# A graph network on one core: DMAs of 53 and 103 rows issued as a multiple of sixteen and a remainder

## The chip, the cores and the metric

The kernel runs on one core of one Trainium2 chip. What is measured is the time of the device in microseconds (us), from a program of some 51,000 instructions on five engines: TensorE (PE), VectorE (DVE), ScalarE (ACT), GpSimd (POOL) and SyncE (SP). SP, ACT and POOL issue DMAs, and sixteen DMA engines carry them out. A "DMA share" of 1.00 in the profile means that all sixteen are busy, and 0.06 is one of sixteen.

## The reference

Four graph layers run over N = 3125 nodes of D = 128 features and E = 53125 edges that are sorted by their target. All four read the same edge fields: source, target, a type of 16, a type of 4, and two weights.

```python
h = relu(layernorm(x)); x = x + L0(h)     # mean of the neighbours, linear, layer norm
h = relu(layernorm(x)); x = x + L1(h)     # two spline convolutions
h = relu(layernorm(x)); x = x + L2(h)     # a small network per relation type (4), then a network per node
h = relu(layernorm(x)); x = x + L3(h)     # three times, l = 0, 1, 2:
    ht    = einsum('nd,rdo->nro', h, W_rel[l])            # 16 relation products of each node
    h_rel = segment_sum(ht[src, etype], dst) + h @ W_loop[l] + b_rel[l]
    z     = (h @ W_gat[l]) ; el, er = per-head scores of z
    alpha = softmax over the edges of a target of leaky_relu(el[src] + er[dst])
    h_gat = segment_sum(alpha * z[src], dst) + b_gat[l]
    h     = relu(concat(h_rel, h_gat) @ W_fuse + b_fuse)  # gated where l == 0
```

## The kernel before

**Tiling.** A tile is P = 128 nodes, one on each partition. 3125 nodes are 24 full tiles and one of 53 nodes, NTABLE = 25 in all. Edges come in groups of GE = 512. 53125 edges are 103 full groups and one of 389, NG = 104 in all. Group g of an edge field is row g of an on-chip array (`erow_i` for the four integer fields, `erow_w` for the two weights).

**Stages.** The program is a chain of phases: load, span, deal, edge, norm, mean, two spline passes (the second is `message_pass`), relation, and the attention layers att0, att1 and att2. Each phase ends in a barrier of all engines (`all_engine_barrier` of `Phase`, L89), and nothing of the next phase is issued ahead of it. A phase may also hold a second part for unusual edge lists, behind a test of the flag `wide` (L131).

**load_phase.** ACT issues the weights (list `plain`, L238) and SP the list `after_zero` (L232), in order: `x` in two DMAs, eight weight slices `wr`, and for each edge field one DMA of 103 rows x 512 elements and one of the single last row. All of them count on one semaphore `loaded`, for whose full count SP and PE wait, so the last load ends the phase.

**Tables.** For each attention layer a table `g_table` in HBM holds, for every node, sixteen rows of ROW = 2 x 128 + 4 = 260 floats: 16 x 260 x 4 = 16,640 bytes for one node. The table of layer 0 is written in `relation_pass` by SP (L1370), those of layers 1 and 2 in att0 and att1 by ACT (`keep_scores`, L1809). A tile is built in one of two staging buffers (called `rel_st` and `acc`, or `att_st` and `x` in the profile), and one DMA takes it out: 128 rows of 16,640 bytes for a full tile (2080 KB), 53 rows (861.2 KB) for the last. The semaphores `stored_row[0]` and `stored_row[1]` count the stores of each buffer. The engines wait for them before they write a buffer again, and at the end of the phase. Behind each tile's rows SP also stores 128 rows of 24 bytes of scores in `er_table` (L1372, L1558), and counts them on `stored_e`. The last tile is the last work of its phase in all three.

The attention layer reads its table by indirect DMAs (L1538) that POOL issues, from the first instruction after the barrier on.

Of the kernel before, what the change touches and what calls it, by code (L numbers as in the profile page):

```python
# [17 lines left out]
P = 128  # L18
# [6 lines left out]
N = 3125  # L25
# [4 lines left out]
NTABLE = -(-N // P)  # L30
TPG = 4
GE = TPG * P
# [6 lines left out]
R4, R16 = 4, 16  # L39
# [7 lines left out]
PARTS = 3  # L47
PAD_NODE = 4000
DEEP = 3
BUFS = 8  # L50
HOTS = 4
SUMS = 2
# [85 lines left out]
def parts(n, per_turn, got, extra_got, counts):  # L138

    out, first = [], 0  # L140
    for extra, sems, stop in ((False, got, NG // per_turn), (True, extra_got, GR // per_turn)):
        out.append(Part(n, first, stop, sems, counts[extra], extra))
        counts[extra] += (stop - first) * 16 * TPG
        first = stop
    return out
# [14 lines left out]

def load_phase(nc, n, a):

    with Phase(nc, "load") as ph:
# [3 lines left out]
        wagg = ph.sb("wagg", [P, 2 * D])  # L169
        wt = ph.ps("wt", [P, 3, D])  # L170
        full, rest = NG - 1, E - (NG - 1) * GE
        xt, xr = N // P, N % P

        def col(v):
# [39 lines left out]
            after_zero.append((n.wr3[half, r, :], a["L2_gnn_Wr3"][r]))  # L214
        for k, name in enumerate(("src", "dst", "edge_type_16", "edge_type_4")):
            after_zero += [
                (n.erow_i[0:full, k, :], a[name][0:full * GE].rearrange("(g e) -> g e", e=GE)),
                (n.erow_i[full:full + 1, k, 0:rest], a[name][full * GE:E].rearrange("(g e) -> g e", g=1)),
            ]
        w0, w1 = a["edge_weight"], a["edge_weight1"].rearrange("e o -> (e o)")  # L220
        for k, w in enumerate((w0, w1)):
            after_zero += [
                (n.erow_w[0:full, k, :], w[0:full * GE].rearrange("(g e) -> g e", e=GE)),
                (n.erow_w[full:full + 1, k, 0:rest], w[full * GE:E].rearrange("(g e) -> g e", g=1)),
            ]

# [394 lines left out]
class Groups:  # L621
# [4 lines left out]
    def __init__(self, ph, nc, n, table, idx, width, mode):  # L626
        self.nc, self.n, self.table, self.idx, self.mode = nc, n, table, idx, mode
        self.regions, self.feats = {"degree": 2, "spline": 2, "plain": 1}[mode], min(width, D)
        self.parts = parts(n, BUFS, n.got, n.extra_got, n.got_counts)
        self.used, self.added, self.cleared = ph.sem("used"), ph.sem("added"), ph.sem("cleared")  # L630
        self.hot = ph.sem("hot")
        self.g = ph.sb("g", [P, BUFS, TPG, width])
        self.oh = ph.sb("oh", [P, HOTS, TPG, 2 if mode == "spline" else 1, WIN])
# [7 lines left out]
    def gather(self, pool, g):  # L641
        b, part = g % BUFS, self.part_of(g)
        if g >= BUFS:
            pool.wait_ge(self.used, g - BUFS + 1)
        for j in range(TPG):
            t = g * TPG + j
            pool.indirect_dma_start(self.g[:, b, j, :], None, self.table,  # L647
                                    bass.IndirectOffsetOnAxis(ap=self.idx[:, t:t + 1], axis=0)).then_inc(part.got[b], 16)
# [21 lines left out]
    def multiply(self, pe, g):  # L670
        b, k, s, part, mode = g % BUFS, g % HOTS, g % SUMS, self.part_of(g), self.mode
        part.arrived(pe, b, g // BUFS)
# [481 lines left out]
def relation_pass(nc, n, m_table, w_rel, table, er_table, x, x_next, ht, ht_next):  # L1154
# [15 lines left out]
    with Phase(nc, "rel") as ph:  # L1170
        e = Groups(ph, nc, n, m_table, n.c_i4, HID, "plain")
# [8 lines left out]
        stored_row = [ph.sem(f"stored_row{k}") for k in range(2)]  # L1180
# [5 lines left out]
        st = [ph.sb("st", [P, R16, ROW]), spare.rearrange("p (r c) -> p r c", c=ROW)]  # L1186
# [5 lines left out]
        halves = [ps[:, 2 * k:2 * k + 2, :].rearrange("p b (r o) -> p (b r) o", o=D) for k in range(2)]  # L1192
        orders = list(zip(e.parts, (main, extra)))

        def rows_of(t):
            full = min(P, N - t * P)
            return table[t * P * R16:(t * P + full) * R16].rearrange("(p r) c -> p (r c)", r=R16), full

        def free_row(eng, k):
            if k >= 2:  # L1200
                eng.wait_ge(stored_row[k % 2], 16 * (k // 2))

        with nc.Block() as block:
            @block.gpsimd
            def _(pool):
                e.gathers(pool)
# [146 lines left out]
            @block.sync  # L1353
            def _(sp):
                times = Counts()
                sp.dma_start(wrel[:, :, :], w_rel.rearrange("r c o -> c r o")).then_inc(loaded, 16)
                out_e, other_e = (tab.rearrange("(t p) c -> p t c", p=P) for tab in er_table)
                sp.wait_ge(parted, 1)
                for pad in (out_e, other_e):
                    sp.dma_start(pad[:, NTABLE:NT, :], er_parts[:, NTABLE:NT, :, :].rearrange("p t h k -> p t (h k)")).then_inc(stored_e, 16)  # L1360
                for part, order in orders:
                    with part.only(sp):
                        for kind, q in order:
                            if kind == "tile":
                                i = times.next(kind)
                                tab, full = rows_of(q)
                                sp.wait_ge(took_a, i + 1)
                                sp.wait_ge(took_b, i + 1)
                                sp.wait_ge(spread, i + 1)
                                sp.dma_start(tab, st[i % 2][0:full, :, :].rearrange("p r c -> p (r c)")).then_inc(stored_row[i % 2], 16)  # L1370
                                sp.wait_ge(parted, i + 2)
                                sp.dma_start(out_e[:, q, :], er_parts[:, q, :, :].rearrange("p h k -> p (h k)")).then_inc(stored_e, 16)  # L1372
                        n_tiles = times.of["tile"]
                        sp.wait_ge(stored_row[0], 16 * (-(-n_tiles // 2)))
                        sp.wait_ge(stored_row[1], 16 * (n_tiles // 2))
                        sp.wait_ge(stored_e, 16 * (2 + n_tiles))


# [47 lines left out]
def attend_layer(nc, n, l, table, er_table, table_next, er_next, flag_table, x_table, w_rel, ht, ht_next, out):  # L1426
# [17 lines left out]
    with Phase(nc, f"att{l}") as ph:  # L1444
# [12 lines left out]
        g = ph.sb("g", [P, 2 * RING, TPG, ROW])  # L1457
# [34 lines left out]
        def steps(part, step, finish, drain):  # L1492

            for st in range(part.first * 2, part.stop * 2):
                step(st // 2, st % 2, st == part.first * 2, st == part.stop * 2 - 1)
            finish(part.stop - 1, 1)
            for kind, q in redo if part.extra else tail:
                drain(kind, q)
# [11 lines left out]
        stored_row = [ph.sem(f"stored_row{k}") for k in range(2)]  # L1510
# [7 lines left out]
        else:  # L1518
            wrel, wz = ph.sb("wrel", [P, R16, D]), ph.sb("wz", [P, D + 2 * H])
            st = [ph.sb("st", [P, R16, ROW]), n.x[:, :].rearrange("p (r c) -> p r c", c=ROW)]  # L1520
            er_new, er_rest = ph.sb("er_new", [P, H]), ph.sb("er_rest", [P, H])
            er_parts = ph.sb("er_parts", [P, H, PARTS], BF16)

        def rows_of(t):
            full = min(P, N - t * P)
            return table_next[t * P * R16:(t * P + full) * R16].rearrange("(p r) c -> p (r c)", r=R16), full

        with nc.Block() as block:
            @block.gpsimd
# [218 lines left out]
            def _(act):  # L1748
                times = Counts()
# [39 lines left out]
                def keep_quarter(t, u):  # L1789
                    i = times.next("tile") if u == 0 else times.of["tile"] - 1  # L1790
                    if u == 0:
                        if i == 1 and l == 0:
                            act.wait_ge(x_moved, 16)
                        if i >= 2:
                            act.wait_ge(stored_row[i % 2], 16 * (i // 2))
                    act.wait_ge(made, 5 * i + u + 1)
                    nc.scalar.copy(st[i % 2][:, 4 * u:4 * u + 4, 0:D], fb[:, u % 2, :].rearrange("p (r o) -> p r o", o=D)).then_inc(took, 1)

                def keep_scores(t):
                    i = times.of["tile"] - 1  # L1800
                    tab, full = rows_of(t)
                    act.wait_ge(made, 5 * i + 5)
                    nc.scalar.copy(st[i % 2][:, :, D:ROW], fb[:, 0, 0:D + H].unsqueeze(1).to_broadcast([P, R16, D + H])).then_inc(rows_ready, 1)
                    if i:
                        act.wait_ge(parted_er, i)
                    nc.scalar.copy(er_new[:, :], fb[:, 0, D + H:D + 2 * H]).then_inc(took, 1)
                    act.wait_ge(took, 5 * i + 4)
                    act.wait_ge(rows_ready, i + 1)
                    act.dma_start(tab, st[i % 2][0:full, :, :].rearrange("p r c -> p (r c)")).then_inc(stored_row[i % 2], 16)  # L1809

                def node(kind, q):
                    if kind == "fuse":
# [25 lines left out]
                for part in both:  # L1838
                    with part.only(act):
                        look_up(part.first, 0, [])  # L1840
                        steps(part, step, lambda i, p: None, node)
                        if not last:
                            for k in range(2):
                                act.wait_ge(stored_row[k], 16 * ((times.of["tile"] + 1 - k) // 2))

            @block.vector
            def _(dve):
# [264 lines left out]
```

## Time and profile before

| | us |
|---|---|
| median of 3 runs | 4321.77 (4316.73 to 4327.12) |
| the profiled execution, its own time | 4321.64 |
| its span, from the first to the last instruction | 4319.9 |
| POOL busy | 2786.9 (65%) |
| PE busy | 2707.6 (63%) |
| DVE busy | 2286.1 (53%) |
| ACT busy | 866.7 (20%) |

The span is 1.7 us shorter than the execution's own time. No engine is busy for more than two thirds of the span. A stage is best read through three views: the waits in it (who waited for whom, total, times, longest), the timeline of the engine that issues its DMAs, and the windows (busy time of each engine in a stretch, the granted clock of TensorE, the share of the DMA engines and GB/s).

### The profile page before, as it was taken

To read this page: it belongs to the slowest core of one execution; us is meant where nothing else is said; L and a number is where in the kernel's file an instruction comes from. 1 tells how busy PE (TensorE), PEld (TensorE's weight loads), DVE (VectorE), ACT (ScalarE), POOL (GpSimd) and SP (SyncE) were. 2 spreads that over 40 slices of the span, in tenths; PEclk is the share of its full clock that TensorE was granted. 3 is DMA by queue.
4 is the path that set the end of the run, shared out by engine and by line. 5 is a ranking of instruction groups with operands and counts; after the bars stand their busy time and mean duration, and the time that the engine had idled before them with its cause. 6 is when DMAs were issued, how large, how long until landed. Compare 5 with 4: busy or idle time off the path is not lost. (4 is left out here: it accounts for less than half of the span.)

```text
span 4319.9 us, 51342 instructions
## 1 busy us (share of the span) xinstructions
PE 2707.6 (63%) x15601; PEld 2090.5 (48%) x15601; DVE 2286.1 (53%) x5882; ACT 866.7 (20%) x1429; POOL 2786.9 (65%) x2930
## 2 busy tenths in 40 slices
PE   0565564566656666456664578887378887277776
PEld 0455553444434544334442466664366665166665
DVE  2333334444445545223342677874477776278776
ACT  0000000000000010011121224444124444222221
POOL 0677775777767777477771777770577773377773
PEclk9778786777778788667676789999689999678888
DMA  2211211112112122124343446665345664344442
GB/s 69 59 55 55 58 57 41 55 56 58 56 46 58 57 58 62 37 82 129 106 168 112 132 110 193 203 202 199 91 109 184 202 201 175 138 111 111 109 113 65
DMA packets 211989, 451.67 MB, mean 105 GB/s; under 512 B 110273, under 2 KB 130289, under 8 KB 202043
## 3 DMA queue, kind: packets, MB, share of 16 engines
q0 software_dynamic: 113152, 261.74, 22.4%
q10 hardware_dynamic: 14748, 106.26, 6.3%
q1 hardware_dynamic: 83774, 79.92, 5.5%
q8 instruction: 142, 2.33, 0.2%
q14 instruction: 173, 1.42, 0.1%
HBM read 277.80 MB, written 169.90 MB: 104 GB/s over the span
## 5 line engine op out<-in xcount | busy, mean ns | idle before, releaser
L1538 POOL DMA_INDIRECT att_g<-g_table,c_i x1248 | 1205.1, 966 | 767.8 <-issue 370.0
L647 POOL DMA_INDIRECT conv_g<-h_table,c_src x832 | 788.9, 948 | 300.0 <-issue 238.4
L680 PE MATMUL conv_sums<-conv_oh,conv_g 128*128 128x256 f32 x1664 | 563.3, 498 | 405.0 <-DMA conv_g<-h_table,c_src 376.9
L680 PEld LDWEIGHTS conv_sums<-conv_oh,conv_g 128*128 128x128 f32 x1664 | 389.2, 245 | 575.4 <-DMA conv_g<-h_table,c_src 481.4
L1603 PE MATMUL att_ps<-att_oh,att_g 128*128 128x128 f32 x2496 | 606.5, 328 | 59.6 <-DVE acc L1872 43.1
L1604 PE MATMUL att_ps<-att_oh,att_g 128*128 128x128 f32 x2496 | 528.8, 297 | 0.0
L647 POOL DMA_INDIRECT mean_g<-h_table,c_src x416 | 395.7, 951 | 173.7 <-issue 165.7
L1603 PEld LDWEIGHTS att_ps<-att_oh,att_g 128*128 128x128 f32 x2496 | 434.1, 214 | 143.2 <-issue 118.0
L647 POOL DMA_INDIRECT rel_g<-m_table,c_i x416 | 394.2, 948 | 163.8 <-issue 162.6
L1604 PEld LDWEIGHTS att_ps<-att_oh,att_g 128*128 128x128 f32 x2496 | 426.8, 214 | 0.0
L682 PE MATMUL mean_sums<-mean_oh,mean_g 128*128 128x128 f32 x832 | 221.9, 359 | 219.1 <-DMA mean_g<-h_table,c_src 208.6
L694 DVE TENSOR_TENSOR acc<-acc,conv_sums 128x256 f32 x208 | 87.3, 420 | 466.3 <-PE conv_sums L680 466.3
L682 PE MATMUL rel_sums<-rel_oh,rel_g 128*64 128x128 f32 x832 | 173.0, 379 | 227.0 <-DMA rel_g<-m_table,c_i 174.9
L1605 PE MATMUL att_ps<-att_ohb,att_exd 128*128 128x128 bf16 x1248 | 289.8, 232 | 0.0
L682 PEld LDWEIGHTS mean_sums<-mean_oh,mean_g 128*128 128x128 f32 x832 | 171.1, 255 | 243.1 <-DMA mean_g<-h_table,c_src 232.3
L667 DVE TENSOR_SCALAR conv_oh<-conv_iota,c_dstl,c_u 128x128 f32<-128x128 f32 x832 | 282.8, 401 | 0.5
L682 PEld LDWEIGHTS rel_sums<-rel_oh,rel_g 128*64 128x64 f32 x832 | 140.8, 197 | 263.5 <-DMA rel_g<-m_table,c_i 197.5
L694 DVE TENSOR_TENSOR acc<-acc,mean_sums 128x256 f32 x104 | 43.9, 422 | 349.0 <-PE mean_sums L684 348.7
L1877 DVE TENSOR_TENSOR att_g<-att_g,att_ps_w 128x512 f32<-128x512 f32 x312 | 214.0, 686 | 8.5 <-PE att_ps_w L1647 7.7
L1756 ACT COPY att_oht<-att_ps_turn 128x512 bf16<-128x512 bf16 x312 | 182.8, 586 | 158.4 <-PE att_ps_turn L1615 158.3
L684 PE MATMUL mean_sums<-mean_oh,ones 128*128 128x128 f32 x832 | 211.4, 347 | 0.0
L1760 ACT CAST att_ohb<-att_oh 128x512 bf16<-128x512 f32 x312 | 192.0, 621 | 74.6 <-DVE att_oh L1855 73.1
(319 smaller groups left out, 4246.8 us busy)
## 6 DMA issues: line engine op xcount, KB each, us to landing
g_table<-att_st ACTq DMA_DIRECT2D x24, 2080.0 KB
g_table<-x ACTq DMA_DIRECT2D x24, 2080.0 KB
g_table<-rel_st SPq DMA_DIRECT2D x12, 2080.0 KB
g_table<-acc SPq DMA_DIRECT2D x12, 2080.0 KB, 8.5
att_g<-g_table,c_i POOLq DMA_INDIRECT x1248
conv_g<-h_table,c_src POOLq DMA_INDIRECT x832, 2.5
mean_g<-h_table,c_src POOLq DMA_INDIRECT x416, 2.5
rel_g<-m_table,c_i POOLq DMA_INDIRECT x416, 2.4
```

The source lines that it names most:

```text
L647: pool.indirect_dma_start(self.g[:, b, j, :], None, self.table, bass.IndirectOffsetOnAxis(ap=self.idx[:, t:t + 1], axis=0)).then_inc(part. ...
L667: v.tensor_scalar(self.oh[:, k, j, 1, :], self.iota, self.n.c_dstl[:, t:t + 1], self.n.c_u[:, t:t + 1], ALU.is_equal, ALU.mult)
L680: ins = mm(self.ps[:, s, 0:2 * WIN], self.g[:, b, j, :], self.oh[:, k, j, :, :].rearrange("p a w -> p (a w)"), start=first, stop=last)
L682: ins = mm(self.ps[0:self.feats, s, 0:WIN], self.g[:, b, j, :], self.oh[:, k, j, 0, :], start=first, stop=last, skip_group_check=True)
L684: ins = mm(self.ps[:, s, WIN:2 * WIN], self.n.ones[:, :], self.oh[:, k, j, 0, :], start=False, stop=last, skip_group_check=True)
L1538: pool.indirect_dma_start(g[:, k, j, :], None, table, bass.IndirectOffsetOnAxis(ap=n.c_i16[:, t:t + 1], axis=0)).then_inc(part.got[k], 16)
L1603: nc.tensor.matmul(ps[:, s % SUMS, 0:WIN], g[:, k, j, 0:D], oh[:, k, j, :], start=j == 0, stop=j == TPG - 1, skip_group_check=True)
L1604: nc.tensor.matmul(ps[:, s % SUMS, WIN:2 * WIN], g[:, k, j, D:2 * D], oh[:, k, j, :], start=False, stop=j == TPG - 1, skip_group_check=True)
L1605: mm = nc.tensor.matmul(ps[:, s % SUMS, 2 * WIN:3 * WIN], exd[:, p, s, j, :, :].rearrange("p h d -> p (h d)"), ohb[:, k, j, :], start=Fals ...
L1756: nc.scalar.copy(oht[:, s, :, :], ps_t[:, :, :]).then_inc(hot_t, 1)
L1760: nc.scalar.copy(ohb[:, RING * p + s, :, :], oh[:, RING * p + s, :, :]).then_inc(half_hot, 1)
L1877: v.tensor_tensor(z, z, w, ALU.mult).then_inc(scaled, 1)
```

## The change

`even_parts(t)` returns the row ranges of tile t: (0, 128) for a full tile, and (0, 48), (48, 53) for the last. `rows_of` gives the rows of the table for such a range. The store of a tile is now a loop over the ranges. In `load_phase` each load of 103 rows becomes one of 96 and one of 7. `stored_of(k, count)` gives the semaphore's value after `count` tiles, with one more store for the last tile. Loads and stores of other shapes stay as they are: `x`'s 53 rows of 512 bytes, the output's last 53 rows, and the single last row of each edge field.

```diff
+QUEUES = 16
+def even_parts(t):
+
+    full = min(P, N - t * P)
+    even = full // QUEUES * QUEUES
+    return [(0, even)] + ([(even, full)] if even < full else [])
+
+
+def rows_of(table, t, lo, hi):
+
+    return table[(t * P + lo) * R16:(t * P + hi) * R16].rearrange("(p r) c -> p (r c)", r=R16)
...
+        even = full // QUEUES * QUEUES
...
-                (n.erow_i[0:full, k, :], a[name][0:full * GE].rearrange("(g e) -> g e", e=GE)),
+                (n.erow_i[0:even, k, :], a[name][0:even * GE].rearrange("(g e) -> g e", e=GE)),
+                (n.erow_i[even:full, k, :], a[name][even * GE:full * GE].rearrange("(g e) -> g e", e=GE)),
...
-                (n.erow_w[0:full, k, :], w[0:full * GE].rearrange("(g e) -> g e", e=GE)),
+                (n.erow_w[0:even, k, :], w[0:even * GE].rearrange("(g e) -> g e", e=GE)),
+                (n.erow_w[even:full, k, :], w[even * GE:full * GE].rearrange("(g e) -> g e", e=GE)),
...
+        def stored_of(k, count):
+
+            return 16 * ((count + 1 - k) // 2 + sum(1 for i in range(NTABLE - 1, count, NTABLE) if i % 2 == k))
...
-                eng.wait_ge(stored_row[k % 2], 16 * (k // 2))
+                eng.wait_ge(stored_row[k % 2], stored_of(k % 2, k - 1))
...
-                                sp.dma_start(tab, st[i % 2][0:full, :, :].rearrange("p r c -> p (r c)")).then_inc(stored_row[i % 2], 16)
+                                for lo, hi in even_parts(q):
+                                    sp.dma_start(rows_of(table, q, lo, hi), st[i % 2][lo:hi, :, :].rearrange("p r c -> p (r c)")).then_inc(stored_row[i % 2], 16)
...
-                    act.dma_start(tab, st[i % 2][0:full, :, :].rearrange("p r c -> p (r c)")).then_inc(stored_row[i % 2], 16)
+                    for lo, hi in even_parts(t):
+                        act.dma_start(rows_of(table_next, t, lo, hi), st[i % 2][lo:hi, :, :].rearrange("p r c -> p (r c)")).then_inc(stored_row[i % 2], 16)
```

SP's queue in the load phase, before: the loads of the first two edge fields, each as partitions x elements.

```order
L232 DMA erow_i<-in_src_dram 103x512
L232 DMA erow_i<-in_src_dram 1x389
L232 DMA erow_i<-in_dst_dram 103x512
L232 DMA erow_i<-in_dst_dram 1x389
L232 DMA erow_i<-in_edge_type_16_dram 103x512
```

The same place in the changed kernel:

```order
L248 DMA erow_i<-in_src_dram 96x512
L248 DMA erow_i<-in_src_dram 7x512
L248 DMA erow_i<-in_src_dram 1x389
L248 DMA erow_i<-in_dst_dram 96x512
L248 DMA erow_i<-in_dst_dram 7x512
```

Each of the six fields now takes three DMAs in the place of two, and nothing changes its place.

ACT's queue at the end of att0, before: the last two tiles, whose staging buffers are `x` and `att0_st`.

```order
L1809 DMA g_table1<-x 128x4160
L1797 COPY att0_st<-att0_fb 128x4x128 x4
L1803 COPY att0_st<-att0_fb 128x16x132
L1806 COPY att0_er_new<-att0_fb 128x4
L1809 DMA g_table1<-att0_st 53x4160
L131 TENSOR_LOAD wide
```

The same place in the changed kernel:

```order
L1825 DMA g_table1<-x 128x4160
L1813 COPY att0_st<-att0_fb 128x4x128 x4
L1818 COPY att0_st<-att0_fb 128x16x132
L1821 COPY att0_er_new<-att0_fb 128x4
L1825 DMA g_table1<-att0_st 48x4160
L1825 DMA g_table1<-att0_st 5x4160
L132 TENSOR_LOAD wide
```

One DMA is added behind the copies of the last tile. It is the same in att1, and on SP at the end of the relation pass.

## Rows read from the trace of the kernel before

**Rows 1.** Waits, 0 to 100 us: engine, line, releaser: us, times, longest.

```profile
PE load_wt L284 <- DMA erow_w<-in_edge_weight_dram: 76.7, 1, 76.7
ACT wagg_t L240 <- PE load_wt L285: 54.8, 1, 54.8
```

**Rows 2.** Timeline of SP's queue, load phase: start, us, line, DMA, count.

```profile
20.84 3.72 SPq L232 DMA_DIRECT2D erow_i<-in_src_dram  x2
24.61 8.98 SPq L232 DMA_DIRECT2D erow_i<-in_dst_dram  x2
...
50.39 17.39 SPq L232 DMA_DIRECT2D erow_w<-in_edge_weight_dram  x4
```

**Rows 3.** Line L232: durations of one issue, ns min/median/max, first and last start.

```profile
L232 SPq DMA_DIRECT2D wr<-in_L_gnn_Wr_dram x8: 596/597/2322, 14.0 to 20.2; - x8
L232 SPq DMA_DIRECT2D erow_i<-in_edge_type_dram x4: 246/4145/8063, 33.6 to 42.3; - x4
```

**Rows 4.** Windows, load phase: busy by engine, PEclk, DMA share, GB/s.

```profile
10.00:20.00 10.00, 0.00 (x0) 0.00 (x0) 0.00 (x0) 0.00 (x0) 0.00 (x0) 1.00 0.97 241
20.00:25.00 5.00, 0.00 (x0) 0.00 (x0) 0.00 (x0) 1.28 (x1) 0.00 (x0) 1.00 0.69 142
...
25.00:67.00 42.00, 0.00 (x0) 0.00 (x0) 0.00 (x0) 0.00 (x0) 0.00 (x0) 1.00 0.07 25
```

**Rows 5.** DMA issues: count, KB each, median us to landing where it is known.

```profile
g_table<-att_st ACTq DMA_DIRECT2D x2, 861.2 KB
...
x_table<-x SPq DMA_DIRECT2D x1, 1664.0 KB, 6.7
...
h_table<-acc SPq DMA_DIRECT2D x6, 256.0 KB, 2.3
...
flag_table<-edge_rb SPq DMA_DIRECT2D x4, 256.0 KB, 3.0
...
h_table<-conv_h SPq DMA_DIRECT2D x1, 128.0 KB, 1.8
```

**Rows 6.** Timeline of SP's queue, end of the relation pass.

```profile
2340.84 0.29 SPq L1370 DMA_DIRECT2D g_table<-rel_st  x1
2341.18 0.35 SPq L1372 DMA_DIRECT2D er_table<-rel_er_parts  x1
2377.37 0.34 SPq L1569 DMA_DIRECT2D x_table<-x  x1
```

**Rows 7.** Waits of SP's queue, 2330 to 2380 us.

```profile
SPq L1376 <- DMA er_table<-rel_er_parts: 33.7, 1, 33.7
```

**Rows 8.** Windows, end of the relation pass.

```profile
2330.00:2332.00 2.00, 2.00 (x6) 0.95 (x5) 0.54 (x4) 1.75 (x1) 0.00 (x0) 1.00 0.94 399
2336.00:2338.00 2.00, 0.00 (x0) 0.00 (x0) 1.64 (x3) 1.01 (x1) 0.00 (x0) 0.55 0.93 399
...
2344.00:2372.00 28.00, 0.00 (x0) 0.00 (x0) 0.00 (x0) 0.00 (x0) 0.00 (x0) 0.50 0.06 27
```

**Rows 9.** Line L1370: table stores of the relation pass, and time to landing.

```profile
L1370 SPq DMA_DIRECT2D g_table<-rel_st x13: 288/327/327, 1908.7 to 2340.8; - x13
L1370 SPq DMA_DIRECT2D g_table<-acc x12: 326/327/327, 1927.0 to 2331.8; - x12
...
DMA to landing us min/median/max: 6.8/8.5/9.6
```

**Rows 10.** Timeline of ACT, end of att0 and start of att1.

```profile
3020.15 0.48 ACTq L1809 DMA_DIRECT2D g_table<-att_st  x1
3058.75 2.98 ACT L1835 ACTIVATE acc<-ones 128x3328 f32<-128x3328 f32 x1 [38.62 <-PEq L89]
```

**Rows 11.** Line L131 (test of `wide`), 3000 to 3070 us.

```profile
L131 SPq TENSOR_LOAD <-wide x1: 276/276/276, 3031.6 to 3031.6; - x1
...
L131 ACTq TENSOR_LOAD <-wide x1: 460/460/460, 3054.4 to 3054.4; - x1
...
L131 ACTq COMPARE_BRANCH  x1: 50/50/50, 3055.1 to 3055.1; - x1
```

**Rows 12.** Timeline of ACT, end of att1 and start of att2.

```profile
3695.93 0.47 ACTq L1809 DMA_DIRECT2D g_table<-att_st  x1
3734.50 2.98 ACT L1835 ACTIVATE acc<-ones 128x3328 f32<-128x3328 f32 x1 [38.59 <-PEq L89]
```

**Rows 13.** Waits of SP's queue, 3000 to 3070 us.

```profile
SPq L131 <- DMA er_table<-att_er_parts: 10.1, 1, 10.1
```

More of the change, by code:

```diff
@@ L1193, in relation_pass @@
         orders = list(zip(e.parts, (main, extra)))
-        def rows_of(t):
-            full = min(P, N - t * P)
-            return table[t * P * R16:(t * P + full) * R16].rearrange("(p r) c -> p (r c)", r=R16), full
+        def stored_of(k, count):
+            return 16 * ((count + 1 - k) // 2 + sum(1 for i in range(NTABLE - 1, count, NTABLE) if i % 2 == k))
         def free_row(eng, k):
             if k >= 2:
-                eng.wait_ge(stored_row[k % 2], 16 * (k // 2))
+                eng.wait_ge(stored_row[k % 2], stored_of(k % 2, k - 1))
         with nc.Block() as block:
@@ L1365, in _ @@
                                 i = times.next(kind)
-                                tab, full = rows_of(q)
                                 sp.wait_ge(took_a, i + 1)
@@ L1373, in _ @@
                         n_tiles = times.of["tile"]
-                        sp.wait_ge(stored_row[0], 16 * (-(-n_tiles // 2)))
-                        sp.wait_ge(stored_row[1], 16 * (n_tiles // 2))
+                        for k in range(2):
+                            sp.wait_ge(stored_row[k], stored_of(k, n_tiles))
                         sp.wait_ge(stored_e, 16 * (2 + n_tiles))
@@ L1522, in attend_layer, with stored_of @@
             er_parts = ph.sb("er_parts", [P, H, PARTS], BF16)
-        def rows_of(t):
-            full = min(P, N - t * P)
-            return table_next[t * P * R16:(t * P + full) * R16].rearrange("(p r) c -> p (r c)", r=R16), full
+        def stored_of(k, count):
+            return 16 * ((count + 1 - k) // 2 + sum(1 for i in range(NTABLE - 1, count, NTABLE) if i % 2 == k))
         with nc.Block() as block:
@@ L1794, in keep_quarter @@
                         if i >= 2:
-                            act.wait_ge(stored_row[i % 2], 16 * (i // 2))
+                            act.wait_ge(stored_row[i % 2], stored_of(i % 2, i - 1))
                     act.wait_ge(made, 5 * i + u + 1)
@@ L1800, in keep_scores @@
                     i = times.of["tile"] - 1
-                    tab, full = rows_of(t)
                     act.wait_ge(made, 5 * i + 5)
@@ L1843, in _ @@
                             for k in range(2):
-                                act.wait_ge(stored_row[k], 16 * ((times.of["tile"] + 1 - k) // 2))
+                                act.wait_ge(stored_row[k], stored_of(k, times.of["tile"]))
             @block.vector
```

## The prediction

> **What bounds the kernel now.** The average over the span tells little: no engine is busy for two thirds of it. So I looked at the stretches in which nothing computes, and asked which DMA ends each. I read the waits first, then the timeline of the queue that issues, then the windows for the DMA share.
>
> In the load phase PE does nothing until 76.7 us, and what releases it is a load of edge weights [rows 1]. ACT stands 54.8 us behind it. SP's queue shows why: from 20.84 us on only the loads of the six edge fields are left, and a pair of them (103 rows and the single row) holds the queue for over 8 us; the last four issues take 17.39 us [rows 2]. In these 42 us no engine computes, and the DMA share is 0.07 at 25 GB/s [rows 4]. One sixteenth is 0.063, so one DMA engine of sixteen works. Before that, from 10 to 20 us, the same phase had a share of 0.97 at 241 GB/s. A load of 103 rows x 2 KB is 211 KB, which at 25 GB/s is 8.4 us: the pace of the queue is that of one engine.
>
> The second place comes three times. At the end of the relation pass SP issues the last table store at 2340.84 us and the scores behind it; the scores land 33.7 us after their issue, and the next phase begins at 2377.37 us [rows 6, 7]. In the 28 us between, all engines are idle and DMA moves 27 GB/s at a share of 0.06, while stores of full tiles just before ran at 399 GB/s [rows 8]. In att0 ACT issues the store at 3020.15 us, and passes its wait at 3054.4 us, where it tests `wide` [rows 10, 11]. In att1 the same store goes out at 3695.93 us, and ACT begins the next phase 38.57 us later, against 38.60 us in att0 [rows 10, 12]. A full tile of 2080 KB lands in 6.8 to 9.6 us [rows 9], but 861.2 KB take 34. So the kernel waits four times for one DMA engine: some 50 us once, some 30 us three times.
>
> **The tables.** The last tile has 53 rows of 16,640 bytes, 882 thousand bytes (the 861.2 KB of [rows 5] in units of 1024). On one engine at 27 GB/s this is 32.7 us, and from issue to ACT's next instruction the trace has 34.25 us (3054.4 - 3020.15) [rows 8, 10, 11]. In the relation pass it is 34.4 us (2341.18 + 0.35 + 33.7 - 2340.84) [rows 6, 7]. I use 34.3 for all three. After the change, if 48 rows go over sixteen engines and 5 rows over five, the busiest engine has 3 + 1 = 4 rows, 66.6 KB. At 399 / 16 = 25 GB/s [rows 8] that is 2.7 us. For the time around the data: 256 KB lands in 2.3 us [rows 5], of which 0.6 us is data at 399 GB/s, so 1.7 us is fixed; 1664 KB lands in 6.7 us, of which 4.3 us is data, so 2.4 us. I take 2.0. The second issue adds 0.33 us [rows 9]. 2.7 + 2.0 + 0.3 = 5.0 us, so a table gains 34.3 - 5.0 = 29.3 us, and the three 87.9 us.
>
> No row shows a store of 48 rows. Its bounds are the whole full tile at its slowest, 9.6 us + 0.3, and the 256 KB store, 2.3 us + 0.3. A table so gains 24.4 to 31.7 us, the three 73 to 95. I stay near the middle of this, since 800 KB lies between 256 and 2080 KB.
>
> What runs under these waits is nothing, so nothing new appears at its own cost. What is late next is the score store: SP waits for it, and it lands 10.1 us after its issue in att0 [rows 13], though it is 3 KB. I put this down to the engine that the big store occupies: a part of every score store must pass it. With 4 rows on that engine in place of 53 I expect 3 to 5 us, about when the rows land. After ACT's wait come the test and a branch that ends at 3055.2 us, and then 3.6 us more until the next phase [rows 10, 11]. They stay.
>
> **The loads.** Six pairs become six triples, 18 issues from 20.84 us on. The data is 6 x 211 KB = 1.27 MB, 5.3 us at 241 GB/s, and the busiest engine has 6 x 7 rows x 2 KB = 86 KB, 3.4 us. So the issues bound the phase, not the data. An issue takes 0.25 us at the least, and 0.60 us while the DMA engines are full [rows 3]. I take 0.45 in the middle, since the weights' backlog (0.69 in 20 to 25 us) is gone within the first few issues: 18 x 0.45 = 8.1 us, the last is out at 28.9 us. It lands 2.3 us later (1.8 to 3.0 for small transfers [rows 5]), at 31.2 us. PE starts there and not at 76.7: 45.5 us gained. Bounds: 0.25 us an issue would be 4.5 us, then the data's 5.3 us bounds, 20.84 + 5.3 + 1.8 = 28 us, 48.7 gained; 0.60 us an issue and 3.0 to land gives 34.6 us, 42.1 gained. ACT's own loads are all issued by then, and its idle 54.8 us [rows 1] say that nothing of it comes later.
>
> **The rest.** The three added issues of the tables are in the sums. `stored_of` changes a value only from the last tile on, so no wait inside a phase moves; the second part of each phase doesn't run (25 stores of the relation pass, not 50 [rows 9]). TensorE's granted clock is at its lower level, 0.50 or 1.2 GHz, during the long waits; at the end of the relation pass it has nearly reached that in 2336 to 2338 us [rows 8], ahead of the last store. With the short wait PE is still idle for some 15 us, so the next phase begins at 1.2 GHz as now: no gain and no loss.
>
> **The sum.** 45.5 + 87.9 = 133.4 us off the profiled execution's own 4321.6 us gives 4188.2 us. The median of the runs, 4321.77, is the same within 0.2 us.
>
> **A rule that speaks against it.** The rows say that one engine works. The Trainium skill, page "DMA: Bandwidth & Descriptors", section "Rules for kernel authors", advises against cutting one transfer over two disjoint parts of the partitions, since both halves use the same sixteen engines and only serialise; by that rule this change would give nothing, as in the first rival. The same page, section "Why a DMA increments its semaphore by 16 and not by 1", says that a transfer uses the largest number up to 16 that divides the slowest dimension of both sides: 1 for 53 and 103, 16 for 48 and 96, 5 and 7 for the remainders; by that rule the sum is the one above. The share of 0.06 and 0.07 for 53 and 103 rows agrees with the second; no row here shows 48 or 96.
>
> **Rivals.** (1) *The pieces aren't spread* (0.03): all of a piece's rows stay on one engine, and the change doesn't do what it says. For it: no row shows such a count spread. Against it: 128 rows run at 399 GB/s. All data time stays, and nine issues of 0.33 us are added: 4321.6 + 3.0 = 4324.6 us, within 0.2%.
>
> (2) *Slower* (0.02): the pieces aren't spread and besides run one behind the other, each waiting for the landing of the one ahead. The place is the ring of the one engine, the price 2.3 us for each of nine added pieces, 20.7 us: 4342.3 us. It decides once a piece adds more than 1 us. Against it: the single-row load behind each 103 rows costs nothing that shows; four issues take 17.39 us for 422 KB, the engine's own 25 GB/s [rows 2, 4].
>
> (3) *Spread over fewer* (0.04): sixteen rows to an engine, so 48 over three and 96 over six. The busiest engine has 17 rows, 283 KB or 10.5 us at 27 GB/s, in place of 2.7: 7.8 us less gain for each table, 23.4 in all. The loads' 6 x 17 x 2 KB are 8.4 us at 25 GB/s, about what the issues take. 4188.2 + 23.4 = 4211.6 us. Against it again: a full tile would need 33 us by that, and lands in 9.6.
>
> (4) *A new last wait* (0.07): the score store still lands 10.1 us after its issue, for a cause of its own. SP then passes at 3031.6 us as now [rows 11], and with the test and the way on that ACT shows after its wait (3058.75 - 3054.4 = 4.35 us) the phase begins at 3036 us. Att0 and att1 gain 22.8 in place of 29.3 us each, the sum 13 us less: 4201 us.
>
> **How the numbers follow.** The forecast has 0.84. Its own range is the bounds of loads and tables, 42.1 to 48.7 and 73 to 95 us: 4178 to 4206 us; the runs before spread by 5 us to either side. I take 4175 to 4207. This holds rival 4 too, and leaves out rivals 1 to 3 and a little of the forecast. A measurement of this kernel tells 0.2%, or 9 us, from no change. Faster: forecast, rivals 3 and 4, 0.95. Same: 0.03. Slower: 0.02.
>
> **What would show it.** Right: PE's first wait ends near 31 us; no window at a share of 0.06 remains in the load phase; between the last table store and the next phase 7 us in the relation pass and about 9 in att0 and att1. The steps fail one by one if the loads' issues take more than 0.6 us each, if a table store lands later than 10 us, if SP rather than ACT passes last in att0, or if a later phase, with all rows the same, takes longer than before.

## The result, and the profile after

| | before | changed |
|---|---|---|
| median of 4 runs, us | 4320.35 (4316.73 to 4327.12) | 4194.88 (4192.2 to 4195.65) |
| profiled execution, us | 4321.64 | 4194.75 |
| its span, us | 4319.9 | 4192.4 |
| PE, DVE, POOL busy, us | 2707.6, 2286.1, 2786.9 | 2701.6, 2290.5, 2783.8 |

The ratio is 0.9707, with a 95% interval of 0.969 to 0.9724: 2.9% faster. The engines do the same work in a span that is 127.5 us shorter. All of the gain is idle time.

The first wait, in the waits of the changed kernel from 0 to 60 us, answers to [rows 1]. It was 76.7 us.

```profile
PE load_wt L300 <- DMA erow_w<-in_edge_weight_dram: 30.5, 1, 30.5
```

SP's queue in the load phase (start, us, line, DMA, count) answers to [rows 2]:

```profile
9.14 5.01 SPq L248 DMA_DIRECT2D x_first<-in_x_dram  x2
14.20 5.84 SPq L248 DMA_DIRECT2D wr<-in_L_gnn_Wr_dram  x8
20.09 1.25 SPq L248 DMA_DIRECT2D erow_i<-in_src_dram  x3
21.38 0.97 SPq L248 DMA_DIRECT2D erow_i<-in_dst_dram  x3
22.39 1.99 SPq L248 DMA_DIRECT2D erow_i<-in_edge_type_dram  x6
24.42 1.99 SPq L248 DMA_DIRECT2D erow_w<-in_edge_weight_dram  x6
```

The eighteen issues take from 20.09 to 26.41 us, 0.35 us each, where twelve had taken 47 us. None is held for 8 us any longer; the longest takes 0.59 us. The windows of the same phase (busy by engine, then granted clock, DMA share, GB/s) answer to [rows 4]:

```profile
10.00:20.00 10.00, 0.00 (x0) 0.00 (x0) 0.00 (x0) 0.00 (x0) 0.00 (x0) 1.00 1.04 248
20.00:25.00 5.00, 0.00 (x0) 0.00 (x0) 0.00 (x0) 1.28 (x1) 0.00 (x0) 1.00 0.70 161
25.00:27.00 2.00, 0.00 (x0) 0.00 (x0) 0.00 (x0) 0.00 (x0) 0.00 (x0) 1.00 1.12 268
27.00:29.00 2.00, 0.00 (x0) 0.00 (x0) 0.00 (x0) 0.00 (x0) 0.00 (x0) 1.00 0.99 248
```

A share above 1.00, as here and below, says that the view adds up the times of an engine's packets, and these can overlap; it is a guide to how many engines work, and no exact fraction. The stretch at a share of 0.07 is gone. SP has issued its last load at 26.4 us, and all DMA engines are busy until 29 us: at the end the data bounds the phase, and not the issues.

SP's queue at the end of the relation pass answers to [rows 6], and the waits of that queue to [rows 7]:

```profile
2289.89 0.94 SPq L1386 DMA_DIRECT2D g_table<-rel_st  x2
2290.87 2.80 SPq L1388 DMA_DIRECT2D er_table<-rel_er_parts  x1
2300.63 0.35 SPq L1585 DMA_DIRECT2D x_table<-x  x1
```

```profile
SPq L1392 <- DMA er_table<-rel_er_parts: 4.8, 1, 4.8
```

The wait for the scores, 4.8 us here, was 33.7 us in the kernel before. From the last table's issue to the next phase there are now 10.7 us, and there were 36.5. In att0 the timeline of ACT and the test of `wide` answer to [rows 10, 11]:

```profile
2946.72 0.94 ACTq L1825 DMA_DIRECT2D g_table<-att_st  x2
2958.89 2.98 ACT L1851 ACTIVATE acc<-ones 128x3328 f32<-128x3328 f32 x1 [12.18 <-PEq L90]
```

```profile
L132 ACTq TENSOR_LOAD <-wide x1: 463/463/463, 2954.6 to 2954.6; - x1
L132 SPq TENSOR_LOAD <-wide x1: 274/274/274, 2954.8 to 2954.8; - x1
```

SP's wait for the score store in att0 answers to [rows 13]:

```profile
SPq L132 <- DMA er_table<-att_er_parts: 6.5, 1, 6.5
```

ACT passes its wait 7.9 us after the issue (34.25 before), and the next phase starts 12.2 us after it (38.6). In att1 it is 12.5 us (38.6). Why it is 7.9 and not the 5.0 of the prediction is seen in the windows behind the store of the relation pass, which answer to [rows 8]:

```profile
2289.90:2291.90 2.00, 0.00 (x0) 0.00 (x0) 0.00 (x0) 0.00 (x0) 0.00 (x0) 0.50 0.90 171
2291.90:2293.90 2.00, 0.00 (x0) 0.00 (x0) 0.00 (x0) 0.00 (x0) 0.00 (x0) 0.50 0.93 183
2293.90:2295.90 2.00, 0.00 (x0) 0.00 (x0) 0.00 (x0) 0.00 (x0) 0.00 (x0) 0.50 0.40 84
```

The DMA engines are busy at 0.90 and 0.93, so the store is spread over about all of them. But they move 171 to 183 GB/s, where whole tiles moved 399 at the same share. The engines were occupied and went at less than half the rate.

The account of the two spans: the load phase gives 46.2 us (76.7 - 30.5), the three gaps give 25.8 + 26.4 + 26.1 = 78.3 us, and the rest 3.0 us, of 127.5.

### The profile page after: what moved, and what is told of

Read it like the earlier page. It is cut to its first block and busy times, and to the rows that moved or that the text cites. A ratio compares the mean times of both kernels' runs of the same rounds, so it can differ in the third digit from the quotient of the medians.

```text
span 4192.4 us, 51351 instructions
## 1 busy us (share of the span) xinstructions
PE 2701.6 (64%) x15601; PEld 2089.4 (50%) x15601; DVE 2290.5 (55%) x5882; ACT 866.1 (21%) x1429; POOL 2783.8 (66%) x2930
## 5 line engine op out<-in xcount | busy, mean ns | idle before, releaser
L1619 PE MATMUL att_ps<-att_oh,att_g 128*128 128x128 f32 x2496 | 606.3, 328 | 63.0 <-DVE acc L1888 46.2
```

Source lines behind the costliest of these rows:

```text
L1619: nc.tensor.matmul(ps[:, s % SUMS, 0:WIN], g[:, k, j, 0:D], oh[:, k, j, :], start=j == 0, stop=j == TPG - 1, skip_group_check=True)
```

## The experiments

In what follows a **gap** is the time from the issue of the last tile's table store (the first of its two DMAs, where there are two) to ACT's first operation in the next phase. All numbers but the medians are from the profiled run of each kernel. "Other phases" is the span without PE's first wait and without the gaps.

| kernel | first wait | gap relation | att0 | att1 | sum of gaps | other phases | median |
|---|---|---|---|---|---|---|---|
| before | 76.7 | 36.5 | 38.6 | 38.6 | 113.7 | 4129.5 | 4320.35 |
| changed | 30.5 | 10.8 | 12.2 | 12.5 | 35.5 | 4126.5 | 4194.88 |
| loads only | 31.2 | 36.6 | 38.5 | 38.7 | 113.8 | 4125.3 | 4270.92 |
| tables only | 76.5 | 10.9 | 12.4 | 12.3 | 35.6 | 4136.9 | 4243.89 |
| partitions 40 to 92 | 30.1 | 8.6 | 10.3 | 10.4 | 29.3 | 4127.3 | 4191.28 |
| partitions 64 to 116 | 31.3 | 10.5 | 12.7 | 12.4 | 35.5 | 4127.7 | 4197.39 |
| 51 and 2 rows | 31.2 | 18.3 | 20.4 | 20.5 | 59.1 | 4127.8 | 4221.7 |
| 52 and 1 rows | 30.6 | 9.4 | 11.5 | 11.9 | 32.7 | 4134.1 | 4194.91 |
| 64 rows from partition 0 | 30.6 | 9.5 | 11.6 | 11.4 | 32.5 | 4127.8 | 4190.2 |
| 64 rows from partition 32 | 30.0 | 7.1 | 8.9 | 9.7 | 25.7 | 4126.6 | 4182.93 |
| changed, again | 30.9 | 10.2 | 12.4 | 12.6 | 35.2 | 4118.8 | 4190.43 |
| 64 rows from 32, again | 30.9 | 7.2 | 8.9 | 10.0 | 26.1 | 4127.2 | 4186.4 |
| x and output cut too | 30.3 | 10.9 | 12.6 | 12.7 | 36.1 | 4128.7 | 4196.32 |

The medians of one group of runs stand beside each other; the kernel before had a median of 4320.35 us in the first, then 4316.93, 4317.98 and 4314.38 us. So I argue with the gaps where a few us matter.

### The two parts alone

```diff
-                (n.erow_i[0:even, k, :], a[name][0:even * GE].rearrange("(g e) -> g e", e=GE)),
-                (n.erow_i[even:full, k, :], a[name][even * GE:full * GE].rearrange("(g e) -> g e", e=GE)),
+                (n.erow_i[0:full, k, :], a[name][0:full * GE].rearrange("(g e) -> g e", e=GE)),
```

This, and the same for `erow_w`, is the kernel with the tables alone. The one with the loads alone returns `[(0, full)]` from `even_parts`.

> Only the six loads of 103 rows are cut into 96 and 7; the table stores go out as 53 rows, as in the kernel before. If the four waits add up independently, PE's first wait ends near 30.5 us as in the changed kernel (it was 76.7), the three gaps from the last table store to the next phase stay at 36.5, 38.6 and 38.6 us, and the time is 4321.6 - 46.2 = 4275 us. Rival: the loads' gain is partly given back by later phases (the changed kernel gained 2.4 us more than its four gaps); then the time is off from 4275 by more than 3 us in one direction and the phases between the gaps show it.

> Only the last tile's stores are cut into 48 and 5 rows; the loads stay at 103 rows. If the parts add up, PE's first wait ends at 76.7 us, the three gaps are 10.7, 12.2 and 12.5 us as in the changed kernel, and the time is 4321.6 - 78.3 = 4243 us. Rival as for the loads alone: the sum of the two parts' gains is not the whole gain of 126.9 us within 4 us.

The loads alone gave 4270.92 us against 4316.93 of the kernel before beside it, 46.0 less (ratio 0.9889, 0.9873 to 0.9906). The tables alone gave 4243.89, 73.0 less (0.9822, 0.9805 to 0.984), where 78.3 had been expected. Their gaps and first waits are those of the table above: each part moves only its own, to within 0.7 us. In the profile of the tables alone the other phases took 4136.9 us, the longest of all. The two gains, 46 and 73, make 119, against the 124 to 125 of the whole, by the medians of its two groups. 119 is 7.9 us short of the 126.9 us of the expectation, more than the 4 us named there for the rival. But the four runs of the tables alone spread over 15 us (4235.93 to 4250.86), and the interval of their ratio is 69 to 84 us of gain, so the times do not decide. The first waits and gaps do add up: 45.4 and 78.3 us in the two parts, 124.5 us in the whole. Whether the phases between give something back stays open within what they vary by.

### Where the rows lie: partitions

The matmuls of the last tile read 40 (or 64) columns further left, so that its nodes come out on partitions 40 to 92 (or 64 to 116); what is computed stays the same. The score store of that tile takes 64 rows in place of 128, with zeros stored for the rest beforehand; this is so in both kernels.

```diff
+def shift_of(t):
+
+    return SHIFT if t == NTABLE - 1 else 0
+def nodes_of(ht, t):
+
+    return ht[:, t * P - shift_of(t):(t + 1) * P - shift_of(t)]
...
-                        act.dma_start(rows_of(table_next, t, lo, hi), st[i % 2][lo:hi, :, :].rearrange("p r c -> p (r c)")).then_inc(stored_row[i % 2], 16)
+                        z = shift_of(t)
+                        act.dma_start(rows_of(table_next, t, lo, hi), st[i % 2][lo + z:hi + z, :, :].rearrange("p r c -> p (r c)")).then_inc(stored_row[i % 2], 16)
```

> The changed kernel, with the last tile's 53 nodes on partitions 40 to 92 in place of 0 to 52 (the matmuls of that tile read the columns 40 further left; the score store takes 64 rows from partition 40, and the table of scores gets its zeros for the rest beforehand). The stores are still 48 and 5 rows. Theory, ports of the on-chip memory: in the changed kernel the store of 48 rows ran at some 150 to 183 GB/s though the share of the sixteen DMA engines was 0.8 to 1.0, because partitions 0 to 63 are reached over half of the ports; on 40 to 92 the rows lie on both sides of 64, so the rate goes to 300 GB/s or more, a store lands 2.5 to 3 us sooner, and the three gaps fall from 10.7, 12.2 and 12.5 to about 8, 9.5 and 9.5 us: 4187 us, 8 less than the changed kernel. Rival, short transfers: 3 rows for each engine are too few to reach the rate, wherever they lie; then the rate stays near 180 GB/s and the time at 4195 us.

> The same with partitions 64 to 116. Ports: all rows lie on one side of 64 again, so the rate and the gaps stay those of the changed kernel, 4195 us. Short transfers: the same, 4195 us. If it is as quick as the run with partitions 40 to 92, the gain there came from something else in the shifted kernel (the smaller score store of 64 rows, or the absence of partitions 0 to 31), not from lying on both sides.

Windows behind the relation pass's store, partitions 64 to 116:

```profile
2289.80:2291.80 2.00, 0.00 (x0) 0.00 (x0) 0.00 (x0) 0.00 (x0) 0.00 (x0) 0.50 0.89 179
2291.80:2293.80 2.00, 0.00 (x0) 0.00 (x0) 0.00 (x0) 0.00 (x0) 0.00 (x0) 0.50 0.92 175
2293.80:2295.80 2.00, 0.00 (x0) 0.00 (x0) 0.00 (x0) 0.00 (x0) 0.00 (x0) 0.50 0.36 84
```

The same windows, partitions 40 to 92:

```profile
2293.00:2295.00 2.00, 0.00 (x0) 0.00 (x0) 0.00 (x0) 0.00 (x0) 0.00 (x0) 0.50 0.66 204
2295.00:2297.00 2.00, 0.00 (x0) 0.00 (x0) 0.00 (x0) 0.00 (x0) 0.00 (x0) 0.50 0.86 242
2297.00:2299.00 2.00, 0.00 (x0) 0.00 (x0) 0.00 (x0) 0.00 (x0) 0.00 (x0) 0.50 0.03 4
```

The two kernels differ in one number, and the first is the changed kernel over again, while the second is through after 4 us. Its gaps are 2.2, 1.8 and 2.1 us shorter, somewhat less than the 2.5 to 3 expected: in the first 4 us the rate is 204 to 242 GB/s and not the 300 that I had written. The medians are 4191.28 and 4197.39 us, some 4 and 2 us above what was expected. Short transfers as such are excluded, because count, size and cut are the same, and so is the smaller score store, which both kernels have.

### Which count of rows: 51 and 2, 52 and 1

```diff
-    return [(0, even)] + ([(even, full)] if even < full else [])
+    return [(0, full)] if full == P else [(0, 51), (51, full)]
```

> The changed kernel, but the last tile's 53 rows are stored as 51 and 2 in place of 48 and 5. If a store is spread over the largest number up to sixteen that divides its count of rows, 51 rows go over 3 DMA engines, 17 rows each, 283 KB, 10.5 us at 27 GB/s: the share of the DMA engines is near 3/16 = 0.19 in that stretch, the three gaps are 10.7, 12.2 and 12.5 us plus about 5 each, and the time is 4210 us. Rival, any cut helps (two DMAs side by side in place of one, or a count that isn't prime): the gaps stay at 11 to 12.5 us, or all 51 rows stay on one engine, and the gaps are those of the kernel before less 1 us.

> The same with 52 and 1 rows. By the divisor, 52 rows go over 13 engines, 4 rows each; the rows lie on the same half of the ports as in the changed kernel, so if the ports bound the store there, the gaps stay within 0.5 us of 10.7, 12.2 and 12.5 us and the time at 4195 us, though three engines have nothing to do. If the engines bounded it (3 + 1 rows on the busiest before, 4 + 1 now), each gap would grow by 0.6 us or more.

With 51 rows, the same windows:

```profile
2291.10:2293.10 2.00, 0.00 (x0) 0.00 (x0) 0.00 (x0) 0.00 (x0) 0.00 (x0) 0.50 0.18 37
2293.10:2295.10 2.00, 0.00 (x0) 0.00 (x0) 0.00 (x0) 0.00 (x0) 0.00 (x0) 0.50 0.18 62
2295.10:2297.10 2.00, 0.00 (x0) 0.00 (x0) 0.00 (x0) 0.00 (x0) 0.00 (x0) 0.50 0.24 68
2297.10:2299.10 2.00, 0.00 (x0) 0.00 (x0) 0.00 (x0) 0.00 (x0) 0.00 (x0) 0.50 0.14 58
2299.10:2303.10 4.00, 0.00 (x0) 0.00 (x0) 0.00 (x0) 0.00 (x0) 0.00 (x0) 0.50 0.19 75
2303.10:2305.10 2.00, 0.00 (x0) 0.00 (x0) 0.00 (x0) 0.00 (x0) 0.00 (x0) 0.50 0.15 58
```

A share of 0.19 is three engines of sixteen, as expected for 51 = 3 x 17. The gaps are 7.5 to 8.2 us longer than in the changed kernel, where I had written 5, with three engines at 27 GB/s each, 81 in all. The windows show 58 to 75 GB/s after a slower start, so the store keeps DMA at work for some 14 us (2291.1 to 2305.1), where the changed kernel's takes some 6: that is the miss. Why an engine moves less than 27 GB/s when three share the work stays open. The median, 4221.7, is 27 us above that of the changed kernel. Two DMAs in the place of one are not what gives the changed kernel its gap; the count is. For the loads no other count was run; there the shares of 0.99 to 1.12 show the spreading.

With 52 rows the first two windows have a share of 0.65 and 0.73, fewer engines than with 48. The gaps are nevertheless 1.4, 0.7 and 0.7 us shorter (against the second profile of the changed kernel 0.8, 0.9 and 0.8). I had expected them the same within 0.5. What it tells is that the engines didn't bound the 48 and 5 rows. Why one row is a better remainder than five wasn't tried further.

### One store of 64 rows, on one side or on both

The tables end 11 nodes later, and the last tile goes out as one DMA of 64 rows.

```diff
-    return [(0, even)] + ([(even, full)] if even < full else [])
+    return [(0, P if t < NTABLE - 1 else 64)]
...
-    g_table = [nc.dram_tensor(f"g_table{k}", (N * R16, ROW), F32).ap() for k in range(2)]
+    g_table = [nc.dram_tensor(f"g_table{k}", (((NTABLE - 1) * P + 64) * R16, ROW), F32).ap() for k in range(2)]
```

The second of the two has `SHIFT = 32` besides, as above, with the score store of 64 rows, so that the same 64 rows of the table lie on partitions 32 to 95.

> The changed kernel, with the last tile stored as one DMA of 64 rows, from partitions 0 to 63, into tables that end 11 nodes later (nobody reads those). 64 rows go over sixteen engines, 4 rows each. Ports: partitions 0 to 63 lie on one side, 8 rows to each port, so the data takes as long as a whole tile, 5.3 us at 200 GB/s, and the gaps are about those of the changed kernel, 10.7, 12.2 and 12.5 us, the second issue saved (0.3 us) and 21% more data (up to 1 us). Time 4195 us. Rival, the second DMA of 5 rows is what slows the changed kernel: then one DMA is quicker by 2 us a gap, 4189 us.

> The same store of 64 rows, but with the tile's nodes from partition 32 on, so that the rows lie on partitions 32 to 95. Ports: 4 rows to each port, sixteen ports, so the data takes 2.7 us at 399 GB/s, and the gaps are those of the run with partitions 40 to 92 (8.6, 10.3 and 10.4 us) or 0.3 us shorter, for the saved issue: 4190 us. Rival (short transfers or the count of rows): the same as from partition 0.

From partition 0:

```profile
2294.60:2296.60 2.00, 0.00 (x0) 0.00 (x0) 0.00 (x0) 0.00 (x0) 0.00 (x0) 0.50 0.64 137
2296.60:2298.60 2.00, 0.00 (x0) 0.00 (x0) 0.00 (x0) 0.00 (x0) 0.00 (x0) 0.50 1.21 250
2298.60:2300.60 2.00, 0.00 (x0) 0.00 (x0) 0.00 (x0) 0.00 (x0) 0.00 (x0) 0.50 0.72 150
```

From partition 32:

```profile
2289.90:2291.90 2.00, 0.00 (x0) 0.00 (x0) 0.00 (x0) 0.00 (x0) 0.00 (x0) 0.50 0.60 254
2291.90:2293.90 2.00, 0.00 (x0) 0.00 (x0) 0.00 (x0) 0.00 (x0) 0.00 (x0) 0.50 0.71 284
2293.90:2295.90 2.00, 0.00 (x0) 0.00 (x0) 0.00 (x0) 0.00 (x0) 0.00 (x0) 0.50 0.01 4
```

The same bytes as one DMA on the same number of engines: from partition 0 they take 6 us at a share above 1 in the middle, from partition 32 less than 4 us at a share of 0.6 to 0.7. 254 GB/s at 0.60 is 423 GB/s for all engines busy, and 250 at 1.21 is 207. The gaps fall by 2.4, 2.7 and 1.6 us, and here the time shows it too: the medians of the one group are 4190.2 and 4182.93 us, 7.3 us apart, and the ranges of their runs (4188.77 to 4192.69 and 4179.63 to 4185.79) do not overlap. Beside partitions 40 to 92, from which 0.3 us less had been expected at the most, the gaps are 0.7 to 1.5 us shorter. In att0 ACT now tests `wide` at 2951.6 us, 4.7 us after the issue, where the prediction had reckoned 5.0 with a second issue and 4.7 without (timeline of ACT, then line L133):

```profile
2946.92 0.59 ACTq L1839 DMA_DIRECT2D g_table<-att_st  x1
2955.80 2.98 ACT L1865 ACTIVATE acc<-ones 128x3328 f32<-128x3328 f32 x1 [8.90 <-PEq L91]
```

```profile
L133 ACTq TENSOR_LOAD <-wide x1: 283/283/283, 2951.6 to 2951.6; - x1
L133 SPq TENSOR_LOAD <-wide x1: 281/281/281, 2952.0 to 2952.0; - x1
```

64 rows from partition 0 are a little quicker than 48 and 5, by 0.5 to 1.2 us a gap, though they move 21% more: where up to 0.7 us longer had been reckoned. The one DMA has the low rate too (207 GB/s as scaled above), so the second DMA isn't what halves the rate. But it costs more than its issue of 0.3 us: the rival named 2 us a gap, and the median, 4190.2, is nearer to its 4189 than to the 4195 expected. Together with the run of 52 and 1 rows this says that the remainder of five rows has a price of its own; what it consists of stays open.

### Once more, side by side, and the two small transfers

> The changed kernel once more, beside the next two on the same chip. 4195 us, gaps of 10.8, 12.2 and 12.5 us within 0.3; the lengths of the phases between the gaps tell how far they vary from one profiled run to the next of the same program (up to 4 us between kernels so far, with the same instructions in them).

> One store of 64 rows from partitions 32 to 95, once more. The three gaps are 7.1, 8.9 and 9.7 us against 10.8, 12.2 and 12.5 in the changed kernel, 9.8 us in all: 4185 us, faster than the changed kernel by 0.23%. If the medians of the two are within 3 us, the gaps' gain is given back in the phases between them.

The changed kernel had 4190.43 us (4187.15 to 4195.89), the one with 64 rows from partition 32 had 4186.4 (4182.99 to 4191.85), 4.0 us less. Its gaps are 10.2, 12.4 and 12.6 us, the first 0.6 us off the 10.8 expected, where 0.3 had been allowed. Those of the other are 9.1 us less in all. The 4.0 us are over the 3 us below which the expectation would have called the gaps' gain given back, but not clear of noise. The ranges of the single runs overlap, and the group's ratios to the kernel before (0.9716, 0.9701 to 0.9731, and 0.9704, 0.9689 to 0.972) do too. The gain is certain in the gaps and only probable in the time. The "other phases" tell why: over all thirteen profiles they lie between 4119 and 4137 us with the same instructions in them, and the changed kernel's second profile has the lowest.

```diff
-            (x3[0:xr, xt, :], a["x"][xt * P:N]),
+            (x3[0:48, xt, :], a["x"][xt * P:xt * P + 48]),
+            (x3[48:xr, xt, :], a["x"][xt * P + 48:N]),
```

The last store of the output is cut by `even_parts` in the same way.

> The changed kernel, and the two transfers of 53 rows x 512 bytes that it left whole (the load of the last rows of x, the last store of the output) cut into 48 and 5 as well. 27 KB on one engine are 1.1 us at 25 GB/s, and the load lies in a stretch in which all DMA engines are busy (share 1.04 from 10 to 20 us) with SP's queue held 4.1 us by it. If the stretch is bound by the data, nothing changes at the start, and at most 0.7 us is gained at the end: 4194 us. Rival: SP's 4.1 us are due to the one engine; then the loads behind go out 3 us sooner, and PE's first wait ends near 27.5 us in place of 30.5.

SP's queue in this kernel:

```profile
9.14 7.72 SPq L249 DMA_DIRECT2D x_first<-in_x_dram  x3
16.91 5.01 SPq L249 DMA_DIRECT2D wr<-in_L_gnn_Wr_dram  x8
21.97 1.26 SPq L249 DMA_DIRECT2D erow_i<-in_src_dram  x3
```

The loads of `x` hold the queue for 7.72 us, 2.7 longer than the two did, and the edge loads go out 1.9 us later. PE's first wait ends at 30.3 us all the same, so the stretch is bound by data. The median is 4196.32 us, not less than the 4190.43 beside it. The rival, that the one engine holds the queue there, is wrong.

## Why the prediction was right, and where it wasn't

The forecast was 4188, the range 4175 to 4207; measured was 4194.88. The sign, the four places and the mechanism (one DMA engine at 25 to 27 GB/s carries each of these transfers) held. Three steps missed.

- **The loads.** Forecast 45.5 us, measured 46.2. But the working had the issues as the bound, at 0.45 us each and the last out at 28.9 us, and said "the issues bound the phase, not the data". They took 0.35 us each and were out at 26.4 us; the DMA engines at a share of 1.12 and 0.99 until 29 us bounded the end. The 1.27 MB had been set at 5.3 us from 20.84 us on, without the weights that were still in the queues. The term came out right by luck, because the two errors cancel.
- **The tables, the term that was mis-sized.** Forecast 29.3 us a table, 87.9 in all; measured 25.8, 26.4 and 26.1, 78.3 in all, so the gaps were 10.8, 12.2 and 12.5 us where 7 and about 9 had been named. The step that failed is "At 399 / 16 = 25 GB/s [rows 8] that is 2.7 us": the rate of an engine was read from stores of whole tiles and carried over to 48 rows. In att0 the landing took 7.9 us and not 5.0. The runs show in its place that rows on one side of partition 64 move more slowly: 171 to 183 GB/s on partitions 0 to 52 and 175 to 179 on 64 to 116, against 204 to 242 on 40 to 92 within the first 4 us, and about half as fast for 64 rows, 207 against 423 (scaled to all engines busy). With both sides in use ACT's wait was 5.8 us for 48 and 5 rows and 4.7 us for one store of 64. So placement is 2.1 of the 2.9 us, and the rest goes with the remainder of five rows.
- **The bounds held.** 24.4 to 31.7 us a table had the slow end from a whole tile, 9.6 us to land, and the measured 7.9 lies nearer to that end (9.9 with the second issue) than to the 5.0 that I took. Going by bytes between 256 and 2080 KB was the wrong scale, since where the rows lie decides besides how many they are.
- **The score store.** Forecast 3 to 5 us in place of 10.1. Measured in att0, the phase of the 10.1 us, 6.5, and 6.8 in att1: this step missed too. The score store does land about when the rows do, as was said. SP tests `wide` at 2954.8 us and ACT at 2954.6, so SP passes last, by 0.2 us, which the prediction had named as a sign of a failed step; it costs no more than that, as the branches of both start at 2955.3 us (in att1 SP's is 0.3 us the later). Rival 4, with SP at 10.1 us, did not come. The cause that was given for the 10.1 us is not shown: with 51 rows, 17 to an engine, the score store took 12.3 us, longer than behind 53 rows on one. In the relation pass, where both stores stand in SP's own queue, it took 33.7 us before and 4.8 after.
- **The rest.** Forecast nothing; measured 3.0 us in 4126. This is within what the same phases vary by, so no cause is sought. The granted clock after the gap in att0 is 0.50 for the next 30 us in both kernels, as was said.
- **The time.** The tables gave 9.6 us less than forecast; the loads gave 0.7 more and the rest 3.0, so the time is off by less than the term that missed.
- **The rivals.** Rivals 1 and 2, no spreading, are excluded by the shares of 0.90 and 0.93. Rival 3, spreading over fewer, is what 51 rows do: 18.3 to 20.5 us a gap.
- **The rules of the skill.** The Trainium skill's page "DMA: Bandwidth & Descriptors", section "Why a DMA increments its semaphore by 16 and not by 1", takes the largest number up to 16 that divides the count. The runs agree for 53 (share 0.06), 103 (0.07), 51 (0.19) and 48 (0.90). The Trainium skill's page "DMA: Bandwidth & Descriptors", section "Rules for kernel authors", advises one transfer in place of two to disjoint halves of the partitions, because both halves use all sixteen engines either way. For 53 and 103 rows, which stay on one engine at shares of 0.06 and 0.07, that reason does not apply, and following the advice would have forgone the whole gain here. For the rate, the Trainium skill's page "SBUF — State Buffer", section "Door 1: The DMA port swizzle (why `[64,N]` ≈ `[32,N]`)", has sixteen ports, eight of them for partitions 0 to 63 and eight for 64 to 127, where partitions 32 apart in the same half share one. By it 0 to 47 has 8 rows on the fullest port, as many as a whole tile, and 32 to 95 has 4. That agrees with all five of the runs on placement. The lower rate is shown; that ports are what lies behind it is the page's reading, which no counter here shows.

## What to carry to other kernels

Look for stretches in which the DMA share is one or a few sixteenths and nothing computes: there the count of rows of one transfer decides, and a count of 53 or 103 should be cut at, or padded to, a multiple of sixteen. Then look at the GB/s beside the share: a high share at half the rate, as with 48 rows on partitions 0 to 47, asks for the rows to lie on both sides of partition 64, which a shifted matmul gave here at no cost that the profiles show (other phases 4126.6 to 4127.3 us, against 4126.5). Cut only what stands on the path: 27 KB in a stretch that is full of other transfers gained nothing.

## What the runs showed that was not expected

- A DMA share near 1 says that the engines are occupied, not that they are quick: 183 GB/s at 0.93 and 399 at 0.94 [rows 8].
- 64 rows on partitions 32 to 95, half of the partitions, move at 254 to 284 GB/s at a share of 0.60 to 0.71, the rate of whole tiles for the engines' busy time; it doesn't take all 128.
- Behind ACT's wait, test and branch there are 3.5 us more until the barrier lets the next phase go (2955.3 to 2958.8 us), and 3.5 to 4.1 us in every one of these gaps between attention layers. With the quickest store it is 3.7 us (2952.1 to 2955.8), against 4.7 from its issue to ACT's test. There SP, which waits for the score store, passes last: it tests `wide` 0.4 us behind ACT, so a still quicker table store should gain nothing unless the scores land sooner too; that was not tried.
- A small store on another engine's queue does not wait for the whole of a big one: 10.1 us behind 53 rows on one DMA engine, 12.3 behind 17 rows on each of three, 6.5 behind 48 and 5, 4.1 with these on partitions 40 to 92, 3.3 behind 64 rows on 32 to 95 (SP's waits in att0). On the same queue it waited 33.7 us.
